# A linear attention block: outputs finished by ScalarE and GpSimd instead of ScalarE ahead and VectorE

## The chip, the cores and the metric

The kernel runs on one core of a Trainium2 chip. The metric is the device time of one execution in microseconds (us); the kernel before has a median of 1424.74 us over three runs. Engines are named as in the profile: PE is TensorE's matmul, DVE is VectorE, ACT is ScalarE, POOL is GpSimd, SP is SyncE, which issues nearly all transfers.

## The reference

For each of 16 images of 256 channels and 4096 positions: a group norm, a linear attention with ReLU, a projection, a batch norm as scale and bias per channel, and the input added back.

```python
q, k, v = relu(w_q @ gn(x)), relu(w_k @ gn(x)), w_v @ gn(x)
kv  = k^T [v, 1]                       # summed over all positions of the image
out = q kv[:, :-1] / (q kv[:, -1] + EPS)
y   = w_proj @ out
x + (y - bn_mean) * scale + bn_beta    # scale = gamma / sqrt(var + eps)
```

## The kernel before

An image is cut into 8 chunks of 512 positions, 128 chunks in all, and a chunk into two units. The kernel has no scheduler: each engine has its own written-out loop over steps `s` (one per chunk) and over `i` in 0, 1, so over halves numbered 2s + i. All loops follow the same numbering and are tied by semaphores. Fp32 values are split into a high and a low f16 part, so each product takes three matmuls.

In half u TensorE runs `keys(u)`, `sums(u - 1)`, (in one half of sixteen) `product`, then `queries` of a chunk QLAG = 10 steps back, and at the end `outputs(output_at[u])`, a unit 12 steps back. In all halves but the last 28, `output_at[half]` is half - 24. `outputs` writes PSUM bank 6 or 7 and waits until the result before last in it has been read.

What the other engines do for a half, in their order:

- ScalarE: `q_hi` (L358) scales the queries of the half before, `k_hi` (L339) makes khi, in even halves `split_hi` (L333) writes the high part of the next chunk's normalised input, in odd halves `add_bias` (L343) adds the channel's bias to x of a later output in place; then `q_relu` (L349).
- VectorE: `denominators` (L544, L547; tiny, they release q_hi), `finish` (L563: output = PSUM times scale plus x with bias), `k_lo` (L539), `q_lo` (L553), in odd halves `channel_stats` (L488) of a chunk to come.
- GpSimd: for each chunk `normalise` (L300, two instructions) and `split_lo` (L305). It is tied to nothing else: `normalise` of the next chunk comes as soon as `split_lo` of this one is done.
- SyncE: store, two transposing transfers and a load for each chunk.

At an image's boundary (first half of a new image, called half 0 below) the sums of the image that ended leave PSUM: ScalarE `sums_out` (L369), VectorE L568, L570, L571 (ksr) and then L574 (the low part, bx). `sums` of the new image, run in half 1, waits for L574. In halves 11, 12 and 13 of an image VectorE also carries the three stages of `group_stats` of the next image (L503 to L510, L516 to L525, L530 to L775); `normalise` of the next image's first chunk, in half 14, waits for the third.

Of the kernel before, what the change touches and what calls it, by code (L numbers as in the profile page):

```python
# [7 lines left out]
ALU = mybir.AluOpType  # L8
ACT = mybir.ActivationFunctionType
AX = mybir.AxisListType.X  # L10

P = 128
# [7 lines left out]
def attention_program(nc, x, w_qkv, w_proj, gamma, beta, bn_mean, bn_var, out):  # L20
    B, C, HH, WW = x.shape
    N = HH * WW
    H = C // P
    PER = C // GROUPS
    CH = 512
    NCH = N // CH
# [10 lines left out]
    NC = NCH * B  # L37
    QLAG = NCH + 2
    OLAG = NCH + 4
    LEAD = NCH + 3  # L40
    XR = 3 * NCH
# [6 lines left out]
    output_at = {}  # L48
    half = 2 * OLAG
# [12 lines left out]
    with ctx:  # L62
        def sb(name, shape, dt=F32):
            return ctx.enter_context(nc.sbuf_tensor(name, shape, dt))

        def sem(name):
            return ctx.enter_context(nc.semaphore(name))

        xs = sb("xs", [P, XR, H, CH])
        xsp = sb("xsp", [P, SR, 2, H, CH], F16)  # L70
        xn = sb("xn", [P, H, CH])
        xt = sb("xt", [P, 2, 2, H, CB, TP], F16)
        khi = sb("khi", [P, 2, 2, C], F16)
        klo = sb("klo", [P, 2, 2, C], F16)
# [126 lines left out]
        s_qlo = sem("s_qlo")  # L201
        s_qt = [sem(f"s_qt{k}") for k in range(2)]
        s_o = sem("s_o")
        s_xb = sem("s_xb")
        s_out = sem("s_out")

        SMALL_LOADS = 4
# [76 lines left out]
        @block.gpsimd  # L284
        def _(pool):
            nc.gpsimd.memset(ident[:, :], 0.0).then_inc(s_id, 1)
            pool.wait_ge(s_id, 1)
            nc.gpsimd.affine_select(out=ident[:, :], in_=ident[:, :], compare_op=ALU.not_equal, fill=1.0,
                                    base=0, pattern=[[-1, P]], channel_multiplier=1).then_inc(s_id, 1)
            pool.wait_ge(s_rrm, 1)  # L290
            nc.gpsimd.partition_all_reduce(rall[:, :], rrm[:, :], P, bass.bass_isa.ReduceOp.max
                                           ).then_inc(s_rall, 1)

            def normalise(g):
                b = g // NCH
                pool.wait_ge(s_norm, b + 1)
                if g:
                    pool.wait_ge(s_xlo, g)
                for h in range(H):
                    nc.gpsimd.tensor_scalar(xn[:, h, :], xs[:, g % XR, h, :], gneg[:, b % 2, h:h + 1],  # L300
                                            grstd[:, b % 2, h:h + 1], ALU.add, ALU.mult).then_inc(s_xn, 1)

            def split_lo(g):
                pool.wait_ge(s_xhi, g + 1)
                nc.gpsimd.tensor_tensor(xsp[:, g % SR, 1], xn[:, :, :], xsp[:, g % SR, 0], ALU.subtract  # L305
                                        ).then_inc(s_xlo, 1)

            for g in range(NC):
                normalise(g)
                split_lo(g)  # L310

        @block.scalar
        def _(act):
# [24 lines left out]
                    act.wait_ge(s_sum, u - 1)  # L338
                A.activation(khi[:, u % 2], ps_k(u), ACT.Relu).then_inc(s_khi, 1)  # L339

            def add_bias(g):
                for h in range(H):
                    A.activation(xs[:, g % XR, h, :], xs[:, g % XR, h, :], ACT.Identity,  # L343
                                 bias=obias[:, h:h + 1], scale=1.0).then_inc(s_xb, 1)

            def q_relu(u):
                act.wait_ge(s_q, u + 1)
# [34 lines left out]

            group_std(0)
            split_hi(0)
            for s in range(NC + OLAG):
                for i in range(2):
                    u = 2 * s + i
                    uq = 2 * (s - QLAG) + i
                    if 0 <= uq - 1 < 2 * NC:
                        q_hi(uq - 1)  # L390
                    if u < 2 * NC:
                        k_hi(u)
                    if i == 0 and s + 1 < NC:
                        split_hi(s + 1)
                    if s and s % NCH == 0 and s <= NC and i == 0:
                        sums_out(s // NCH - 1)
                        queries_weights(s // NCH - 1)
                    if s == 0 and i == 0:
                        act.wait_ge(s_wt, 3)
                        A.activation(pvt[:, 0], ps_two(7), ACT.Copy, scale=SPLIT).then_inc(s_wthi, 1)  # L400
                    if i == 1 and 0 <= s - 2 < NC:
                        if s == 2:
                            act.wait_ge(s_consts, 1)
                        add_bias(s - 2)
                    if i == 1 and s % NCH == NCH - 2 and s + 2 < NC:
                        group_std(s // NCH + 1)
                    if s > 2 and s % NCH == 2 and s <= NC + 2 and i == 0:
                        product_hi(s // NCH - 1)
                    if 0 <= uq < 2 * NC:
                        q_relu(uq)  # L410

        @block.vector
        def _(dve):
# [142 lines left out]
                                                  ALU.mult, ALU.subtract)  # L556
                last.then_inc(s_qlo, 1)

            def finish(u):
                g, h = divmod(u, 2)  # L560
                dve.wait_ge(s_o, u + 1)
                dve.wait_ge(s_xb, u + 1)
                V.scalar_tensor_tensor(xs[:, g % XR, h, :], ps[:, 6 + h, :], oscale[:, h:h + 1],  # L563
                                       xs[:, g % XR, h, :], ALU.mult, ALU.add).then_inc(s_out, 1)

            def sums_out(b):
                dve.wait_ge(s_sum, 2 * NCH * (b + 1))
                V.tensor_scalar(ksum[:, :], ps[:, 0:H, P], TINY, 1.0 / SPLIT, ALU.max, ALU.mult).then_inc(s_ksum, 1)  # L568
# [39 lines left out]
            for s in range(HALVES // 2 + 1):  # L608
                for i in range(2):
                    u = 2 * s + i  # L610
                    uq = 2 * (s - QLAG) + i - 1
                    uo = output_at.get(u - 1, -1)
                    if 0 <= uq < 2 * NC:
                        denominators(uq)
                    if 0 <= uo < 2 * NC:
                        finish(uo)
                    if u < 2 * NC:
                        k_lo(u)
                    if 0 <= uq < 2 * NC:
                        q_lo(uq)  # L620
                    if s == 0 and i == 0:
                        vectors()
                        channel_stats(NCH)
                        projection_lo()
                    if s == 0 and i == 1:
                        channel_stats(NCH + 1)
                    if s and s % NCH == 0 and s <= NC and i == 0:
                        sums_out(s // NCH - 1)
                        queries_weights(s // NCH - 1)
                    if s > 2 and s % NCH == 2 and s <= NC + 2 and i == 0:  # L630
                        product_lo(s // NCH - 1)
                    if i == 1 and s + LEAD - 1 < NC:
                        channel_stats(s + LEAD - 1)
                    if i == 1 and s % NCH == NCH - 3 and s + 3 < NC:
                        stages = list(group_stats(s // NCH + 1))
                    if stages:
                        stages.pop(0)()

        @block.tensor
        def _(pe):  # L640
# [64 lines left out]
            def outputs(u):  # L705
# [4 lines left out]
                if i == 0:  # L710
                    pe.wait_ge(s_qt[g % 2], 16 * (g // 2 + 1))
                if u >= 2:
                    pe.wait_ge(s_out, u - 1)
                at = slice(i * P, (i + 1) * P)
                for h in range(H):
                    q_high, q_low = turned(g)[:, 0, h, :], turned(g)[:, 1, h, :]
# [5 lines left out]
            def product(b):  # L722
                pe.wait_ge(s_by, 16 * (b + 1))
                if b == 0:
                    pe.wait_ge(s_pvlo, 1)
                else:
                    pe.wait_ge(s_out, 2 * (NCH * (b + 1) + 2 - OLAG))
                kxt = by[:, b % 2, 0]
                for h in range(H):
                    for i in range(H):  # L730
# [65 lines left out]
```

## Time and profile before

| | |
|---|---|
| median of three runs | 1424.74 us (1422.83 to 1425.78) |
| profiled execution, its own time | 1423.89 us |
| its span | 1422.1 us |
| PE busy | 97% of the span |
| DVE, ACT, POOL busy | 70%, 62%, 33% |
| granted TensorE clock | 0.997 |

The span is the time between the first and the last instruction of the profiled execution; its own time is 1.8 us longer. A half takes TensorE 5.24 us in the middle of the run. PE's busy time has modelled ends, so that a matmul of 0.27 us in the records starts 0.11 us after the one before it.

### The profile page before, as it was taken

The numbers are of one execution on the slowest core, as the hardware profiler recorded it, in microseconds if no ns is written. First come the engines' busy times: TensorE is split into PE (matmuls) and PEld (weight loads), VectorE is DVE, ScalarE is ACT, GpSimd is POOL, SyncE is SP. The second block draws the span as 40 slices with busy tenths as digits, with TensorE's granted clock in tenths as the row PEclk, the third lists the DMA queues.
The fourth block names the chain that finished last, engine by engine and source line by source line (L and its number), as shares of the span: only waits on it lengthen the run. The fifth ranks groups of instructions, "written<-read, shape, count | busy, mean of one in ns | idle before, by whom it ended". The sixth has DMA issues, their size and how long they took to land.

```text
span 1422.1 us, 29272 instructions
## 1 busy us (share of the span) xinstructions
PE 1377.9 (97%) x10964; PEld 1071.7 (75%) x10964; DVE 992.0 (70%) x2242; ACT 885.9 (62%) x2278; POOL 473.3 (33%) x391
## 2 busy tenths in 40 slices
PE   3889999999999999999999999999999999999998
PEld 2778777777777777777777777777777777777764
DVE  5557867677686776867677686776867677675476
ACT  2456666656666666666656666666666656666664
POOL 2553333324333333333324333333333324333100
PEclk9999999999999999999999999999999999999999
DMA  6788998989999898998989888998998989876678
GB/s 207 148 175 182 208 204 198 211 199 204 205 200 214 192 222 194 207 209 195 213 199 212 202 195 213 185 228 195 208 211 193 213 195 218 197 161 146 139 169 202
DMA packets 637181, 279.80 MB, mean 197 GB/s; under 512 B 570992, under 2 KB 571248, under 8 KB 637040
## 3 DMA queue, kind: packets, MB, share of 16 engines
q1 hardware_dynamic: 635680, 277.66, 87.8%
q8 instruction: 87, 1.43, 0.4%
q10 hardware_dynamic: 1360, 0.27, 0.1%
q14 instruction: 54, 0.44, 0.1%
HBM read 68.16 MB, written 67.11 MB: 95 GB/s over the span
## 4 chain that ended last, share of the span: by engine, by line
PE 86%; ACT 1%; DVE 1%; issue 0%; ACTq 0%; DVEq 0%
PE ps L700 7%; PE ps L702 7%; PE ps L701 7%; PE ps L717 7%; PE ps L719 7%; PE ps L718 7%; PE ps L682 7%; PE ps L683 7%; PE ps L684 7%; PE ps L663 7%; PE ps L665 7%; PE ps L664 7%; PE ps L732 0%; PE ps L733 0%; PE ps L734 0%; ACT ps L349 0%
## 5 line engine op out<-in xcount | busy, mean ns | idle before, releaser
L305 POOL TENSOR_TENSOR xsp<-xn,xsp 128x1024 f16<-128x1024 f32 x128 | 272.1, 2126 | 719.2 <-ACT xsp L333 719.2
L358 ACT ACTIVATE late<-ps,rden 128x256 f16<-128x256 f32 x512 | 214.5, 470 | 258.1 <-DVE rden L547 258.1
L539 DVE SCALAR_TENSOR_TENSOR klo<-ps,khi 128x512 f16<-128x512 f32 x256 | 177.0, 691 | 245.7 <-ACT khi L339 245.3
L663 PE MATMUL ps<-wkh,xsp 128*128 128x256 f16 x1024 | 280.5, 274 | 12.1 <-POOL xsp L305 12.1
L682 PE MATMUL ps<-xt,khi 128*128 128x258 f16 x1024 | 280.8, 274 | 8.0 <-DVE klo L539 5.7
L684 PE MATMUL ps<-xt,klo 128*128 128x258 f16 x1024 | 281.8, 275 | 0.0
L700 PE MATMUL ps<-by,xsp 128*128 128x256 f16 x1024 | 278.8, 272 | 2.7 <-DVE late L553 2.7
L664 PE MATMUL ps<-wkl,xsp 128*128 128x256 f16 x1024 | 280.5, 274 | 0.0
L665 PE MATMUL ps<-wkh,xsp 128*128 128x256 f16 x1024 | 280.4, 274 | 0.0
L683 PE MATMUL ps<-xt,khi 128*128 128x256 f16 x1024 | 279.7, 273 | 0.0
L702 PE MATMUL ps<-by,xsp 128*128 128x256 f16 x1024 | 279.1, 273 | 0.0
L701 PE MATMUL ps<-by,xsp 128*128 128x256 f16 x1024 | 279.0, 272 | 0.0
L349 ACT ACTIVATE ps<-ps 128x256 f32<-128x256 f32 x512 | 192.1, 375 | 125.1 <-PE ps L702 125.1
L300 POOL TENSOR_SCALAR xn<-xs,gneg,grstd 128x512 f32<-128x512 f32 x256 | 200.1, 791 | 129.2 <-DVEq L533 109.4
L553 DVE SCALAR_TENSOR_TENSOR late<-ps,rden,late 128x256 f16<-128x256 f32 x512 | 222.0, 475 | 7.0 <-ACT late L358 7.0
L339 ACT ACTIVATE khi<-ps 128x512 f16<-128x512 f32 x256 | 152.8, 597 | 72.3 <-PE ps L665 70.5
L563 DVE SCALAR_TENSOR_TENSOR xs<-ps,oscale,xs 128x512 f32<-128x512 f32 x256 | 191.7, 749 | 3.7 <-PE ps L719 3.7
L544 DVE TENSOR_SCALAR lifted<-den,deps 128x2 f32<-128x2 f32 x256 | 100.4, 392 | 119.0 <-ACT ps L349 116.3
L717 PE MATMUL ps<-late,mt 128*128 128x512 f16 x480 | 181.9, 379 | 0.0
L718 PE MATMUL ps<-late,mt 128*128 128x512 f16 x480 | 181.9, 379 | 0.0
L719 PE MATMUL ps<-late,mt 128*128 128x512 f16 x480 | 181.9, 379 | 0.0
L343 ACT ACTIVATE xs<-xs,obias 128x512 f32<-128x512 f32 x256 | 170.4, 720 | 0.0
(101 smaller groups left out, 1808.9 us busy)
## 6 DMA issues: line engine op xcount, KB each, us to landing
xs<-in_x SPq DMA_DIRECT2D x128, 512.0 KB, 4.5
out<-xs SPq DMA_DIRECT2D x127, 512.0 KB, 3.2
xt<-xsp SPq DMA_TRANSPOSE x128, 4.9
late<-late SPq DMA_TRANSPOSE x120, 4.6
late<-in_L_conv_w_qkv SPq DMA_DIRECT2D x1, 768.0 KB, 5.3
out<-xs SPq DMA_DIRECT2D x2, 256.0 KB, 3.0
late<-in_L_conv_w_proj ACTq DMA_DIRECT2D x1, 256.0 KB, 5.5
by<-bx SPq DMA_TRANSPOSE x16, 4.9
```

The source lines that it names most:

```text
L663: T.matmul(k_out, x_hi[:, h, at], wkh[:, h, :], start=(h == 0), stop=False)
L664: T.matmul(k_out, x_hi[:, h, at], wkl[:, h, :], start=False, stop=False)
L665: last = T.matmul(k_out, x_lo[:, h, at], wkh[:, h, :], start=False, stop=(h == H - 1))
L682: T.matmul(ps_sum(h), kh, ones, start=(first and n == 0), stop=False)
L683: T.matmul(ps_sum(h)[:, :, 0:P], kh, lo, start=False, stop=False)
L684: last = T.matmul(ps_sum(h), kl, ones, start=False, stop=(final and n == 1))
L700: T.matmul(q_out, x_hi[:, h, at], wq[:, 0, h, :], start=(h == 0), stop=False)
L701: T.matmul(q_out, x_hi[:, h, at], wq[:, 1, h, :], start=False, stop=False)
L702: last = T.matmul(q_out, x_lo[:, h, at], wq[:, 0, h, :], start=False, stop=(h == H - 1))
L717: T.matmul(ps[:, 6 + i, :], mt[:, b % 2, h, 0, at], q_high, start=(h == 0), stop=False)
L718: T.matmul(ps[:, 6 + i, :], mt[:, b % 2, h, 0, at], q_low, start=False, stop=False)
L719: last = T.matmul(ps[:, 6 + i, :], mt[:, b % 2, h, 1, at], q_high, start=False, stop=(h == H - 1))
```

## The change

Biases are no longer added to x ahead, and VectorE has no `finish`. ScalarE reads the output from PSUM, with scale and bias in one instruction, into a new buffer `y` of one chunk, and GpSimd adds x to it. The semaphore `s_y` tells that ScalarE has read the bank, `s_out` that GpSimd has added. TensorE waits for `s_y`, the store for `s_out`.

```diff
+        y = sb("y", [P, H, CH])
...
-            for g in range(NC):
-                normalise(g)
-                split_lo(g)
+            def add_input(u):
+                g, h = divmod(u, 2)
+                pool.wait_ge(s_y, u + 1)
+                if h == 0:
+                    pool.wait_ge(s_xlo, g + 1)
+                nc.gpsimd.tensor_tensor(xs[:, g % XR, h, :], y[:, h, :], xs[:, g % XR, h, :], ALU.add
+                                        ).then_inc(s_out, 1)
+
+            normalise(0)
+            split_lo(0)
+            for half in range(HALVES + 1):
+                s, i = divmod(half, 2)
+                if half - 1 in output_at:
+                    add_input(output_at[half - 1])
+                if i == 0 and s + 1 < NC:
+                    normalise(s + 1)
+                    split_lo(s + 1)
...
-            def add_bias(g):
-                for h in range(H):
-                    A.activation(xs[:, g % XR, h, :], xs[:, g % XR, h, :], ACT.Identity,
-                                 bias=obias[:, h:h + 1], scale=1.0).then_inc(s_xb, 1)
+            def finish(u):
+                g, h = divmod(u, 2)
+                if u == 0:
+                    act.wait_ge(s_consts, 1)
+                act.wait_ge(s_o, u + 1)
+                if g:
+                    act.wait_ge(s_out, u - 1)
+                A.activation(y[:, h, :], ps[:, 6 + h, :], ACT.Identity, bias=obias[:, h:h + 1],
+                             scale=oscale[:, h:h + 1]).then_inc(s_y, 1)
...
+                    if u - 1 in output_at:
+                        finish(output_at[u - 1])
                     if 0 <= uq - 1 < 2 * NC:
                         q_hi(uq - 1)
...
-            def finish(u):
-                g, h = divmod(u, 2)
-                dve.wait_ge(s_o, u + 1)
-                dve.wait_ge(s_xb, u + 1)
-                V.scalar_tensor_tensor(xs[:, g % XR, h, :], ps[:, 6 + h, :], oscale[:, h:h + 1],
-                                       xs[:, g % XR, h, :], ALU.mult, ALU.add).then_inc(s_out, 1)
...
-                    if 0 <= uo < 2 * NC:
-                        finish(uo)
...
-                    pe.wait_ge(s_out, u - 1)
+                    pe.wait_ge(s_y, u - 1)
...
-                    pe.wait_ge(s_out, 2 * (NCH * (b + 1) + 2 - OLAG))
+                    pe.wait_ge(s_y, 2 * (NCH * (b + 1) + 2 - OLAG))
```

GpSimd's row in the middle of the run, before (L300 is `normalise`, L305 `split_lo`):

```order
L300 TENSOR_SCALAR xn<-xs,gneg,grstd 128x512 x2
L305 TENSOR_TENSOR xsp<-xn,xsp 128x1024
L300 TENSOR_SCALAR xn<-xs,gneg,grstd 128x512 x2
L305 TENSOR_TENSOR xsp<-xn,xsp 128x1024
L300 TENSOR_SCALAR xn<-xs,gneg,grstd 128x512 x2
```

The same place in the change (L301 is `normalise`, L306 `split_lo`, L314 `add_input`; of the two additions between, the first belongs to the odd half and the second to the even half whose `normalise` follows):

```order
L306 TENSOR_TENSOR xsp<-xn,xsp 128x1024
L314 TENSOR_TENSOR xs<-y,xs 128x512 x2
L301 TENSOR_SCALAR xn<-xs,gneg,grstd 128x512 x2
L306 TENSOR_TENSOR xsp<-xn,xsp 128x1024
L314 TENSOR_TENSOR xs<-y,xs 128x512 x2
```

`normalise` of a chunk, which stood right behind `split_lo` of the one before, now stands behind two additions, the second of which needs the output that TensorE ends as this half begins.

ScalarE's row at an image's boundary, before (from the last odd half of one image; L369 and L375 read the sums and the weights into bx):

```order
L358 ACTIVATE late<-ps,rden 128x2x128 x2
L339 ACTIVATE khi<-ps 128x512
L343 ACTIVATE xs<-xs,obias 128x512 x2
L349 ACTIVATE ps,den<-ps 128x256 x2
L358 ACTIVATE late<-ps,rden 128x2x128 x2
L339 ACTIVATE khi<-ps 128x512
L333 CAST xsp<-xn 128x1024
L369 ACTIVATE bx<-ps,rks 128x2x128 x2
L375 ACTIVATE bx<-wnq,ksr 128x2x128 x2
L349 ACTIVATE ps,den<-ps 128x256 x2
```

And in the change (L363 is the new `finish`, L378 `q_hi`, L354 `k_hi`, L348 `split_hi`, L369 `q_relu`, L389 and L395 the two of bx):

```order
L354 ACTIVATE khi<-ps 128x512
L369 ACTIVATE ps,den<-ps 128x256 x2
L363 ACTIVATE y<-ps,obias,oscale 128x512
L378 ACTIVATE late<-ps,rden 128x2x128 x2
L354 ACTIVATE khi<-ps 128x512
L348 CAST xsp<-xn 128x1024
L389 ACTIVATE bx<-ps,rks 128x2x128 x2
L395 ACTIVATE bx<-wnq,ksr 128x2x128 x2
L369 ACTIVATE ps,den<-ps 128x256 x2
L363 ACTIVATE y<-ps,obias,oscale 128x512
```

The two additions of biases in an odd half are gone, and one reading of an output stands at the head of each half, ahead of `q_hi`.

## Rows read from the trace of the kernel before

**Rows 1.** The page: an engine's busy time, then groups of instructions (count, busy, mean ns, idle before)

```profile
PE 1377.9 (97%) x10964; PEld 1071.7 (75%) x10964; DVE 992.0 (70%) x2242; ACT 885.9 (62%) x2278; POOL 473.3 (33%) x391
...
L305 POOL TENSOR_TENSOR xsp<-xn,xsp 128x1024 f16<-128x1024 f32 x128 | 272.1, 2126 | 719.2 <-ACT xsp L333 719.2
...
L343 ACT ACTIVATE xs<-xs,obias 128x512 f32<-128x512 f32 x256 | 170.4, 720 | 0.0
```

**Rows 2.** Busy time in one stretch: length, each engine's us, clock, DMA share, GB/s

```profile
600.00:682.00 82.00, 82.00 (x663) 64.31 (x661) 59.30 (x135) 52.17 (x135) 28.46 (x24) 1.00 0.94 206
```

**Rows 3.** Timeline, all engines, one boundary: start, us, engine, line, what, idle before

```profile
584.13 0.27 PE L663 MATMUL ps<-wkh,xsp 128*128 128x256 f16 x1
...
586.11 0.60 ACT L339 ACTIVATE khi<-ps 128x512 f16<-128x512 f32 x1
586.59 1.05 ACT L333 CAST xsp<-xn 128x1024 f16<-128x1024 f32 x1
586.74 0.69 DVE L539 SCALAR_TENSOR_TENSOR klo<-ps,khi 128x512 f16<-128x512 f32 x1 [0.73 <-ACT khi L339]
...
587.72 2.13 POOL L305 TENSOR_TENSOR xsp<-xn,xsp 128x1024 f16<-128x1024 f32 x1 [5.29 <-ACT xsp L333]
...
588.39 1.47 DVE L571 TENSOR_TENSOR ksr<-ksum,rho 128x2 f32<-128x2 f32 x1
...
589.37 0.27 PE L663 MATMUL ps<-wkh,xsp 128*128 128x256 f16 x1
...
589.79 0.86 DVE L574 SCALAR_TENSOR_TENSOR bx<-ps,rks,bx 128x256 f16<-128x256 f32 x2
...
590.71 0.28 PE L682 MATMUL ps<-xt,khi 128*128 128x258 f16 x1
```

**Rows 4.** Timeline, halves 12 to 15 of the next image (half 12 begins at 648.38, half 16 at 669.34)

```profile
649.30 0.23 DVE L544 TENSOR_SCALAR lifted<-den,deps 128x2 f32<-128x2 f32 x1
...
652.10 2.12 POOL L305 TENSOR_TENSOR xsp<-xn,xsp 128x1024 f16<-128x1024 f32 x1 [7.27 <-ACT xsp L333]
...
652.51 1.77 DVE L516 TENSOR_TENSOR gdev<-cst_t,gexp 128x32 f32<-128x32 f32 x1
...
655.53 0.22 DVE L544 TENSOR_SCALAR lifted<-den,deps 128x2 f32<-128x2 f32 x1
...
656.72 0.60 ACT L339 ACTIVATE khi<-ps 128x512 f16<-128x512 f32 x1
...
661.03 1.52 POOL L300 TENSOR_SCALAR xn<-xs,gneg,grstd 128x512 f32<-128x512 f32 x2 [6.80 <-DVEq L533]
...
663.82 2.12 POOL L305 TENSOR_TENSOR xsp<-xn,xsp 128x1024 f16<-128x1024 f32 x1 [1.27 <-ACT xsp L333]
...
664.54 1.42 DVE L544 TENSOR_SCALAR lifted<-den,deps 128x2 f32<-128x2 f32 x1 [0.23 <-ACT ps L349]
```

**Rows 5.** Timeline of GpSimd and VectorE at the start of the run

```profile
36.57 1.51 POOL L300 TENSOR_SCALAR xn<-xs,gneg,grstd 128x512 f32<-128x512 f32 x2 [0.18 <-POOL xsp L305]
...
36.87 0.47 DVE L473 TENSOR_TENSOR bs<-bs,bn 128x2 f32<-128x2 f32 x1
37.38 0.21 DVE L474 TENSOR_TENSOR bs<-bs,bn 128x2 f32<-128x2 f32 x1
37.62 0.47 DVE L475 TENSOR_TENSOR obias<-bn,bs 128x2 f32<-128x2 f32 x1
```

**Rows 6.** Timeline: a wait of TensorE at a boundary, its last waits, the last output

```profile
164.66 0.28 PE L682 MATMUL ps<-xt,khi 128*128 128x258 f16 x1 [0.76 <-DVE bx L574]
...
1365.75 0.27 PE L732 MATMUL ps<-pvt,by 128*128 128x256 f16 x1 [1.64 <-DVE xs L563]
...
1376.94 0.28 PE L700 MATMUL ps<-by,xsp 128*128 128x256 f16 x1 [0.59 <-DVE late L553]
...
1409.96 0.38 PE L717 MATMUL ps<-xsp,mt 128*128 128x512 f16 x1 [1.35 <-DVE xs L563]
...
1417.93 0.75 DVE L563 SCALAR_TENSOR_TENSOR xs<-ps,oscale,xs 128x512 f32<-128x512 f32 x1 [0.54 <-PE ps L719]
```

More of the change, by code:

```diff
@@ L203, in attention_program @@
         s_o = sem("s_o")
-        s_xb = sem("s_xb")
+        s_y = sem("s_y")
         s_out = sem("s_out")
@@ L384, in _ @@
             split_hi(0)
-            for s in range(NC + OLAG):
+            for s in range(HALVES // 2 + 1):
                 for i in range(2):
@@ L400, in _ @@
                         A.activation(pvt[:, 0], ps_two(7), ACT.Copy, scale=SPLIT).then_inc(s_wthi, 1)
[L401 to L404, printed above, removed]
                     if i == 1 and s % NCH == NCH - 2 and s + 2 < NC:
@@ L611, in _ @@
                     uq = 2 * (s - QLAG) + i - 1
-                    uo = output_at.get(u - 1, -1)
                     if 0 <= uq < 2 * NC:
                         denominators(uq)
-                    if 0 <= uo < 2 * NC:
-                        finish(uo)
                     if u < 2 * NC:
```

## The prediction

> **What bounds the kernel now.** I read the page first, for shares: PE 97%, VectorE 70%, ScalarE 62%, GpSimd 33% [rows 1]. Then the stretches, to see whether TensorE ever waits in the middle: in 600 to 682 us it is busy 82.00 of 82.00 us at full clock [rows 2]; the waits lie in the first 92 us, at 165 and behind 1357. So VectorE's 192 us of `finish` are work beside TensorE, and taking them away gains nothing by itself. The question is only whether some wait that now ends just in time will end late. The timeline shows where that is nearest, an image's boundary [rows 3]. Half 0 begins at 584.13, half 1 at 589.37, so a half is 5.24 us; `keys` of half 1 last 1.31, and `sums` could start at 590.68. They start at 590.71, behind the last bx of VectorE (589.79 + 0.86 = 590.65). That chain has no slack at all.
>
> **The chain at the boundary, from rows 3.** Call K the start of khi (L339) after the start of its half; here K = 586.11 - 584.13 = 1.98. `split_hi` starts at K + 0.48 and `split_lo` on GpSimd at K + 1.61, lasting 2.13 to K + 3.74. VectorE does klo at K + 0.63, q_lo, then ksr (L571) at K + 2.28. That instruction on 2 elements takes 1.47 us and ends 0.01 after `split_lo`: it waits for GpSimd. Then bx ends at K + 4.54 and TensorE starts at K + 4.6 = 6.58, against 6.55 when it is free. So: whatever moves K at a boundary moves TensorE, one to one.
>
> **What the change does to GpSimd's order.** Before, `normalise` of the next chunk is done half a chunk ahead. Now it waits for an addition, that for ScalarE's reading of an output, and that for TensorE, which ends this output as the half begins. Prices: the new reading lies between a 512 wide relu out of PSUM (0.60, L339 [rows 3]) and one with a bias out of SBUF (0.72, L343 [rows 1]); I take 0.70, as it has scale and bias. An addition of 512 lies between one `normalise` instruction (half of 1.52, 0.76 [rows 4]) and a whole `split_lo` (2.13, if nearly all were fixed cost); I take half a `split_lo`, 1.07, since it too is a two-input operation. Then in each even half: reading 0.20 to 0.90 (TensorE's result is seen 0.2 late), addition 0.99 to 2.06, `normalise` 2.06 to 3.58, `split_hi` not before 3.64, `split_lo` 4.8 to 6.9.
>
> In ordinary halves this costs nothing: `keys` of the next chunk need `split_lo` at 10.5. The denominators (L544) of an even half will be held by `split_lo` until 1.7 in the odd half, as L544 is held for 1.42 at 664.54 until the `split_lo` of 663.82 ends [rows 4]. From there, with the same steps (q_hi 0.26 behind L544's end, khi 0.73 later, klo, q_lo, statistics): odd halves have K = 2.7, their L544 comes at 0.64 of the next half, before the addition at 0.99, and even halves have K = 1.8. khi is needed only so that klo (K + 1.38) is there at 6.55. This repeats, with no wait of TensorE. A boundary met in this state would even gain: `split_hi` would stand still until 3.64, `split_lo` until 4.8, and ksr at 1.83 + 2.28 = 4.1 would run free.
>
> **But halves 11 to 13 carry the group statistics.** Their first stage sits ahead of L544 of half 12. Before, that L544 began at 649.30 - 648.38 = 0.92 [rows 4], with khi of half 11 at its earliest, 1.31 + 0.2 = 1.5; now khi is at 2.7, so L544 at 2.1 (the stage's last step waits for the addition until 2.06, just in time). K(12) = 2.1 + 1.18 = 3.3, `split_hi` 3.77, `split_lo` 4.9 to 7.05. The second stage starts at 3.3 + 2.02 = 5.3 and is held until 7.05, as L516 was held by the `split_lo` of 652.10 [rows 4]. Behind `split_lo` now stands an addition (7.05 to 8.12), which was not there; it holds the later steps of the stage (L519) until its end. L544 comes at 8.74, which is 3.50 in half 13; before it was 655.53 - 653.62 = 1.9. So K(13) = 4.7, before 656.72 - 653.62 = 3.1. TensorE does not wait yet: klo is there at 6.07 of 6.55. The third stage, `normalise` in half 14 (before 661.03 - 658.86 = 2.2, now 3.8) and its `split_hi` all go 1.6 later. By the steps of before, K of the boundary is K(13) - 1.1: it was 3.1 - 1.1 = 2.0, as measured, and becomes 3.58.
>
> **Price of a boundary.** ksr at 5.87 finds `split_lo` at work (5.2 to 7.3); `sums` start at 3.58 + 4.60 = 8.18 instead of 6.55: 1.63 us. Lower bound of the collision: if K is only a little over 2.5, `split_hi` starts at 3.64, `split_lo` ends at 6.9, TensorE starts at 7.8: 1.23. Upper: the L544 in half 0, which I have at 2.4 just as `normalise` starts, is held by its first instruction: K = 4.3, 2.4 us. Of the boundaries, that after the first image has no outputs ahead of it, and the last two have no statistics of chunks to come in the way, so 13 count: 21.2 us (16 to 31). The waits of before at these places go: 0.76 at 165 us [rows 6] and 0.03 at thirteen others [rows 3], -1.15.
>
> **The end**, where a half is only queries and outputs (2.6 us). The `product` no longer waits for VectorE's finish behind a ScalarE that was held up by biases (1.64 [rows 6]): step by step it comes 1.4 earlier. ScalarE's reading now stands ahead of q_hi: q_hi goes 0.55 later, which shows only at the wait behind a half without outputs (0.59 [rows 6]), three times: +1.65. The wait of 1.35 at 1409.96, where finish stood behind q_lo, shrinks by 1.0. The last output costs 0.70 + 1.07 + 0.1 instead of 0.75 [rows 6]: +1.1. Sum +0.3. GpSimd's 1.07 stays below the 1.295 of an output there. At the start of the run there are no outputs; the biases gone from ScalarE there stood in front of no wait.
>
> **Sum.** 1423.89 + 21.2 - 1.15 + 0.3 = 1444.2 for an execution like the profiled one. The runs' median lies 0.85 above that one, so 1445.0.
>
> **A rule against a row.** When VectorE's small instruction comes just after a GpSimd instruction has begun, does it wait? L474 starts at 37.38, 0.05 behind the second `normalise` instruction (36.57 + 0.75 = 37.32), and takes 0.21; L475, 0.30 behind, takes 0.47 and ends with it; L473 got in between the first and the second [rows 5]. So there is a small gap at each start, and I used it twice. The Trainium skill (SBUF — State Buffer, Who interferes with whom) says that of such a pair whoever issues first gets the shared pair of ports for the whole instruction and the other fully blocks. By it L474 would have waited; the row shows that it didn't. The sum is 1444.2 by the row and 1467.6 by the rule (rival 1).
>
> **Rivals.**
> 1. *Holding from the first moment.* Then L544 in half 12 waits for the first instruction of `normalise` (to 2.8), and the addition behind `split_lo` holds the whole second stage: K(13) = 6.0. klo is 0.8 late in half 13 and 0.3 in half 14, and the boundary pays 2.35: 3.4 x 13 = 44.6, so 1423.9 - 0.85 + 44.6 = 1467.6. For it: L475. Against: L474.
> 2. *The other side: no boundary gets late.* It decides at K = 2.5 in half 0, below which `split_hi` still waits for `normalise` and ksr is free. It needs statistics that aren't held behind `split_lo`, an L544 in half 13 at 2.4 rather than 3.5. For it: VectorE has 0.75 us less in each half, and the chain has many steps which I may have too late. Against: finish ran beside q_hi and khi, and VectorE still stood idle 0.73 behind it [rows 3]. Time: 1423.9 - 1.15 + 0.3 = 1423.1, or 1423.9 with the median's 0.85.
> 3. *The addition is mostly fixed cost*, 2.1 us. Every `split_lo` is 1.06 later, the odd halves collide too, TensorE waits some 5 us an image (a guess from rival 1's 3.4 plus 1.06 and more) and 0.8 for each of the last 8 outputs: 1423.9 + 13 x 5 + 6.4, about 1495.
> 4. *Faster*: rival 2 with the end's gains and without its losses, 1423.9 - 1.15 - 1.4 - 1.0 = 1420.3.
>
> **How the numbers follow.** What can be told from no change is 0.2%, 2.8 us. Chances: my forecast 0.55 (its own range 1439 to 1455), rival 1 0.20, rival 2 0.16, rival 3 0.05, rival 4 0.04. Slower 0.80, same 0.16, faster 0.04. The range has to reach from rival 2 (1423) to rival 1 with a little over its sum (1470); rivals 3 and 4 stay outside.
>
> **What the profile after would show.** The reading of y at about 0.70 and the addition near 1.07. A `split_lo` starting 4.8 into an even half. TensorE with no wait in ordinary halves, and one wait of 1.2 to 2.4 us per image before the `sums` of half 1, put down to bx, while ksr shows over 1 us. khi of half 13 at 4.7. If that wait is missing, rival 2; if `sums` also waits for klo in halves 14 and 15, rival 1. What would make me wrong besides: a collision a tenth of a microsecond off, since several starts lie that near each other.

## The result and the profile after

The changed kernel takes 1464.36 us (four runs, 1463.74 to 1464.79), the kernel before on the same chip 1423.9. The ratio is 1.0282 (1.0265 to 1.0300): 2.8% slower. The forecast was 1445.0 in 1423 to 1470, so the direction is right and the time lies in the range, but the added time is +40 us where the sum had +21. The time lies outside the forecast's own range, 1439 to 1455; the stated range holds it only because it was drawn to take in rival 1, whose sum was 1467.6.

The page of the changed kernel, to be read against [rows 1]:

```profile
PE 1383.2 (95%) x10964; PEld 1068.3 (73%) x10964; DVE 898.7 (61%) x1986; ACT 895.5 (61%) x2278; POOL 786.6 (54%) x647
...
L314 POOL TENSOR_TENSOR xs<-y,xs 128x512 f32<-128x512 f32 x256 | 324.1, 1266 | 447.4 <-ACT y L363 447.3
...
L562 DVE TENSOR_SCALAR lifted<-den,deps 128x2 f32<-128x2 f32 x256 | 169.8, 663 | 103.5 <-ACT ps L369 98.6
L363 ACT ACTIVATE y<-ps,obias,oscale 128x512 f32<-128x512 f32 x256 | 197.7, 773 | 53.4 <-PE ps L727 53.3
L301 POOL TENSOR_SCALAR xn<-xs,gneg,grstd 128x512 f32<-128x512 f32 x256 | 194.4, 769 | 28.1 <-DVEq L551 26.0
```

GpSimd has 313 us more to do, and VectorE 93 less, where `finish` alone was 192: much of the rest came back as longer small instructions. The addition takes 1.266 us (I had 1.07) and the reading that makes y 0.773 (0.70). The row to stop at is L562, the denominators: an instruction on 2 elements with a mean of 663 ns. Undisturbed it takes 0.22 [rows 4]; in the kernel before its line was

```profile
L544 DVE TENSOR_SCALAR lifted<-den,deps 128x2 f32<-128x2 f32 x256 | 100.4, 392 | 119.0 <-ACT ps L349 116.3
```

So it is held more often now, and for longer.

The same stretch view for 82.90 us of the changed kernel, to be read against [rows 2] (length, PE, PEld, DVE, ACT, POOL, clock, DMA share, GB/s), and TensorE's waits over the run (total us, times, longest):

```profile
584.50:667.40 82.90, 80.39 (x644) 62.35 (x642) 52.53 (x115) 52.05 (x134) 45.59 (x38) 1.00 0.90 200
```

```profile
PE ps L690 <- DVE bx L585: 23.3, 14, 1.8
PE ps L690 <- DVE klo L557: 16.1, 29, 4.0
...
PE ps L708 <- DVE late L571: 4.6, 4, 1.2
```

The granted clock is 1.00 in both stretches, so the clock has no part in it. TensorE is idle 2.51 of 82.90 us, and the waits are of two kinds: 14 behind bx, each ahead of a boundary's `sums` (L690 is what L682 was before), and 29 behind klo, where the kernel before had 2.

The timeline of the changed kernel shows where they lie. Half 12 begins at 577.57, half 13 at 582.81, half 14 at 588.05, half 15 at 594.16, the next image's half 0 at 599.73 and half 1 at 604.97:

```profile
577.77 0.78 ACT L363 ACTIVATE y<-ps,obias,oscale 128x512 f32<-128x512 f32 x1 [0.44 <-PE ps L727]
578.62 1.27 POOL L314 TENSOR_TENSOR xs<-y,xs 128x512 f32<-128x512 f32 x1 [3.21 <-ACT y L363]
579.61 0.32 DVE L528 TENSOR_SCALAR gexp<-gsum 128x32 f32<-128x32 f32 x1
579.88 1.52 POOL L301 TENSOR_SCALAR xn<-xs,gneg,grstd 128x512 f32<-128x512 f32 x2
579.96 0.70 DVE L562 TENSOR_SCALAR lifted<-den,deps 128x2 f32<-128x2 f32 x1
581.62 0.60 ACT L354 ACTIVATE khi<-ps 128x512 f16<-128x512 f32 x1
583.24 2.12 POOL L306 TENSOR_TENSOR xsp<-xn,xsp 128x1024 f16<-128x1024 f32 x1 [1.85 <-ACT xsp L348]
583.65 1.76 DVE L534 TENSOR_TENSOR gdev<-cst_t,gexp 128x32 f32<-128x32 f32 x1
585.32 1.26 POOL L314 TENSOR_TENSOR xs<-y,xs 128x512 f32<-128x512 f32 x1
585.45 1.19 DVE L535 TENSOR_TENSOR gsq<-gdev 128x32 f32<-128x32 f32 x1
587.66 0.22 DVE L562 TENSOR_SCALAR lifted<-den,deps 128x2 f32<-128x2 f32 x1
588.84 0.60 ACT L354 ACTIVATE khi<-ps 128x512 f16<-128x512 f32 x1
590.22 0.28 PE L690 MATMUL ps<-xt,khi 128*128 128x258 f16 x1 [0.69 <-DVE klo L557]
595.80 0.27 PE L690 MATMUL ps<-xt,khi 128*128 128x258 f16 x1 [0.16 <-DVE klo L557]
603.45 0.60 ACT L354 ACTIVATE khi<-ps 128x512 f16<-128x512 f32 x1
605.11 2.13 POOL L306 TENSOR_TENSOR xsp<-xn,xsp 128x1024 f16<-128x1024 f32 x1 [1.16 <-ACT xsp L348]
605.47 0.15 DVE L579 TENSOR_SCALAR ksum<-ps 128x2 f32<-128x2 f32 x1
605.65 0.17 DVE L581 RECIPROCAL rks<-ksum 128x2 f32<-128x2 f32 x1
605.74 1.52 DVE L582 TENSOR_TENSOR ksr<-ksum,rho 128x2 f32<-128x2 f32 x1
607.17 0.86 DVE L585 SCALAR_TENSOR_TENSOR bx<-ps,rks,bx 128x256 f16<-128x256 f32 x2
608.10 0.28 PE L690 MATMUL ps<-xt,khi 128*128 128x258 f16 x1 [1.65 <-DVE bx L585]
```

Follow it from the top. The addition begins when y is there and ends at 579.88. `normalise` begins in that moment. L562 is recorded 0.08 later and ends at 580.66, when the first of `normalise`'s two instructions is over (0.76 of 1.52). khi is then at 581.62, 4.05 into half 12. In half 13's first stretch L534 ends with `split_lo`, and L535, recorded 0.13 behind the start of the addition, ends with the addition at 586.6. L562 is at 587.66, khi at 588.84: K(13) = 588.84 - 582.81 = 6.03. klo is late for `sums` in half 14 and once more in half 15, and at the boundary ksr, 1.52 us long, runs into `split_lo` at 605.11 and makes bx late. Two other small instructions (L579 and L581) run in the midst of the same `split_lo` in 0.15 and 0.17 us: not every small instruction is held.

How much a wait costs: the idle times are 0.69, 0.16 and 1.65, in sum 2.50, but the three halves are 0.87, 0.32 and 1.82 longer than 5.24, in sum 3.01. A matmul recorded with 0.28 us is otherwise followed by the next 0.11 after its start, so each stop costs 0.17 more than its idle time. The image's period is 88.20 us and was 85.20.

**The whole difference.** At the first boundary that has outputs ahead of it (the row at 164.66 in [rows 6]) the changed kernel is 2.44 us behind, at the last such boundary, which the kernel before reaches at 1187.11 us, it is 38.36 behind: 35.9 for twelve images, 2.99 each. The last 2.5 come behind it: 1.0 in the last image, nearly all of it a wait for klo, and 1.5 at the end. In sum 40.9, the difference of the spans (1463.0 and 1422.1). The end of the changed kernel, against [rows 6]:

```profile
1398.08 0.28 PE L708 MATMUL ps<-by,xsp 128*128 128x256 f16 x1 [1.03 <-DVE late L571]
1404.42 0.27 PE L740 MATMUL ps<-pvt,by 128*128 128x256 f16 x1 [0.96 <-ACT y L363]
1416.30 0.28 PE L708 MATMUL ps<-by,xsp 128*128 128x256 f16 x1 [1.20 <-DVE late L571]
...
1450.00 0.38 PE L725 MATMUL ps<-xsp,mt 128*128 128x512 f16 x1 [0.57 <-ACT y L363]
...
1457.96 0.78 ACT L363 ACTIVATE y<-ps,obias,oscale 128x512 f32<-128x512 f32 x1 [0.52 <-PE ps L727]
```

### The profile page after: what moved, and what is told of

Same layout as the page of the kernel before. It is cut to its first block and busy times, and to the rows that moved or that the text cites. A ratio compares the mean times of both kernels' runs of the same rounds, so it can differ in the third digit from the quotient of the medians.

```text
span 1463.0 us, 29399 instructions
## 1 busy us (share of the span) xinstructions
PE 1383.2 (95%) x10964; PEld 1068.3 (73%) x10964; DVE 898.7 (61%) x1986; ACT 895.5 (61%) x2278; POOL 786.6 (54%) x647
## 5 line engine op out<-in xcount | busy, mean ns | idle before, releaser
L314 POOL TENSOR_TENSOR xs<-y,xs 128x512 f32<-128x512 f32 x256 | 324.1, 1266 | 447.4 <-ACT y L363 447.3
L378 ACT ACTIVATE late<-ps,rden 128x256 f16<-128x256 f32 x512 | 213.8, 469 | 257.7 <-DVE rden L565 257.7
L306 POOL TENSOR_TENSOR xsp<-xn,xsp 128x1024 f16<-128x1024 f32 x128 | 272.2, 2127 | 184.4 <-ACT xsp L348 184.4
L690 PE MATMUL ps<-xt,khi 128*128 128x258 f16 x1024 | 280.2, 274 | 40.8 <-DVE bx L585 23.3
L369 ACT ACTIVATE ps<-ps 128x256 f32<-128x256 f32 x512 | 191.9, 375 | 77.6 <-PE ps L710 75.4
L562 DVE TENSOR_SCALAR lifted<-den,deps 128x2 f32<-128x2 f32 x256 | 169.8, 663 | 103.5 <-ACT ps L369 98.6
L363 ACT ACTIVATE y<-ps,obias,oscale 128x512 f32<-128x512 f32 x256 | 197.7, 773 | 53.4 <-PE ps L727 53.3
L301 POOL TENSOR_SCALAR xn<-xs,gneg,grstd 128x512 f32<-128x512 f32 x256 | 194.4, 769 | 28.1 <-DVEq L551 26.0
L348 ACT CAST xsp<-xn 128x1024 f16<-128x1024 f32 x128 | 133.9, 1046 | 87.5 <-POOL xn L301 87.5
```

What stands on the lines that cost most here:

```text
L314: nc.gpsimd.tensor_tensor(xs[:, g % XR, h, :], y[:, h, :], xs[:, g % XR, h, :], ALU.add).then_inc(s_out, 1)
L690: T.matmul(ps_sum(h), kh, ones, start=(first and n == 0), stop=False)
```

## The experiments

The first theory, A, was that of the prediction. GpSimd's new order makes `split_lo` late, and through the statistics of halves 11 to 13 khi of the boundary. Against it stood that the additions themselves hold VectorE (B), and that ScalarE's reading ahead of q_hi delays it (C). Where the expectations name their theories otherwise, they say so themselves.

**Order alone.** VectorE finishes the outputs as before. GpSimd has no additions, but `normalise` waits for the output for which it waits in the change:

```diff
-            for g in range(NC):
-                normalise(g)
-                split_lo(g)
+            normalise(0)
+            split_lo(0)
+            for s in range(NC - 1):
+                if 2 * s - 1 in output_at:
+                    pool.wait_ge(s_out, output_at[2 * s - 1] + 1)
+                normalise(s + 1)
+                split_lo(s + 1)
```

> The kernel before with one thing added: in each even half GpSimd's normalise waits until VectorE has finished the output of the half before. No additions on GpSimd, no reading on ScalarE. Theory A (order: normalise goes late, so split_lo starts near 4.8 to 5 in an even half and holds the group statistics and ksr): waits of TensorE at each boundary of 1.2 to 1.7 us, 13 times, 1440 to 1446 us. Theory B (what costs is that GpSimd's additions hold VectorE's small instructions) and theory C (ScalarE's reading ahead of q_hi): no change, 1424.

Measured 1433.48 us, 1.0067 (1.0052 to 1.0082), against 1424.28: +9 us. A boundary in the timeline of this kernel (half 15 begins at 583.40, half 0 at 588.64, half 1 at 593.88):

```profile
584.25 2.13 POOL L305 TENSOR_TENSOR xsp<-xn,xsp 128x1024 f16<-128x1024 f32 x1 [1.16 <-ACT xsp L337]
...
584.98 1.43 DVE L548 TENSOR_SCALAR lifted<-den,deps 128x2 f32<-128x2 f32 x1 [1.31 <-ACT ps L353]
...
591.77 1.52 POOL L300 TENSOR_SCALAR xn<-xs,gneg,grstd 128x512 f32<-128x512 f32 x2 [5.38 <-DVE xs L567]
...
594.05 0.14 DVE L575 TENSOR_TENSOR ksr<-ksum,rho 128x2 f32<-128x2 f32 x1
...
594.45 2.13 POOL L305 TENSOR_TENSOR xsp<-xn,xsp 128x1024 f16<-128x1024 f32 x1 [1.16 <-ACT xsp L337]
594.78 0.88 DVE L578 SCALAR_TENSOR_TENSOR bx<-ps,rks,bx 128x256 f16<-128x256 f32 x2 [0.59 <-ACT bx L373]
...
595.71 0.28 PE L686 MATMUL ps<-xt,khi 128*128 128x258 f16 x1 [0.35 <-DVE bx L578]
```

The tie alone is enough to make a boundary late, and it does it with khi at K = 3.11. But ksr takes 0.14 here: it comes before `split_lo`, and so the price is 0.5 us and not the 1.2 that the rule of the prediction gives for this K. Nor does it come by the path of theory A: khi of halves 11 to 13 is within 0.11 of where it was (the table below), and the lateness begins in half 15, where the later `split_lo` holds L548 until 3.01 into the half; before it was 1.86.

The tie costs 9 us. That isn't the whole price of a late `normalise`: with the tie it begins 1.06 into an ordinary even half, in the change 2.30, and before it was done half a chunk ahead. What the full lateness costs without additions was not run.

**Additions of 8 columns.** The order and the waits of the change, short additions. x is added back in 8 of the 512 columns of a unit only.

```diff
-                nc.gpsimd.tensor_tensor(xs[:, g % XR, h, :], y[:, h, :], xs[:, g % XR, h, :], ALU.add
+                nc.gpsimd.tensor_tensor(xs[:, g % XR, h, 0:8], y[:, h, 0:8], xs[:, g % XR, h, 0:8], ALU.add
```

> The changed kernel with additions of 8 elements instead of 512 (x is added back in 8 of 512 columns only), all waits and the order kept. Theory A: split_lo ends 1.1 earlier, but the second stage of the statistics is still held to its end; khi of half 13 at about 4.3, boundary waits of 1.2 to 1.4 us and none in halves 14 and 15: about 1441. Theory B: near the kernel before, 1425. Theory C: no change from the changed kernel, 1464.

Measured 1430.03 us, 1.0048 (1.0033 to 1.0063), against 1424.28: +6. The short addition takes 0.20 us. ScalarE's readings are all there, in their place ahead of q_hi, so theory C falls, and the length of the additions decides over the remaining 34 us. It does so in two ways that this run doesn't separate: a short addition holds VectorE for less time, and `normalise` behind it begins 1.25 into an ordinary even half instead of 2.30.

**`normalise` first.** In an even half `normalise` of the next chunk stands ahead of the addition, and `split_lo` behind it:

```diff
+                if i == 0 and s + 1 < NC:
+                    normalise(s + 1)
                 if half - 1 in output_at:
                     add_input(output_at[half - 1])
                 if i == 0 and s + 1 < NC:
-                    normalise(s + 1)
                     split_lo(s + 1)
```

> The changed kernel with normalise put ahead of the addition in each even half (normalise, addition, split_lo); full additions. Theory A alone: order as before, so about 1426 (before plus some 2 at the end). Theory B: still held at L562 of half 13 (by the addition at 1.05 to 2.31) and again at the boundary, K = 3.5 there, 1.55 us per boundary: about 1446. Theory C: 1464.

Measured 1446.11 us, 1.0151 (1.0134 to 1.0168): B. At 7 of the 12 boundaries from the third to the fourteenth K(12) is back at 2.20, near the 2.11 of before, and still K(13) is 4.14. (At the other five K(12) is 3.31, for a reason that the next kernels show.) What makes K(13) late stands in the timeline of a half 13 that begins at 664.22:

```profile
665.28 1.27 POOL L314 TENSOR_TENSOR xs<-y,xs 128x512 f32<-128x512 f32 x1 [0.37 <-ACT y L364]
665.44 1.15 DVE L538 TENSOR_SCALAR gexp<-gsum 128x32 f32<-128x32 f32 x1
...
687.86 0.28 PE L691 MATMUL ps<-xt,khi 128*128 128x258 f16 x1 [1.20 <-DVE bx L586]
```

L538, 0.18 us undisturbed, ends with the addition at 666.6, and the boundary behind it is 1.2 us late. Additions that make no `normalise` wait still cost 22 us, and the rows show them holding VectorE.

**`normalise` first, and additions let in by VectorE.** Besides, an addition now waits in even halves for the reciprocals and in odd halves for khi, after which VectorE has no small instruction in view:

```diff
+                    if i == 0 and 0 < half - 2 * QLAG:
+                        pool.wait_ge(s_rden, min(half - 2 * QLAG, 2 * NC))
+                    if i == 1 and half < 2 * NC:
+                        pool.wait_ge(s_khi, half + 1)
```

> As e3, and each addition also waits: in even halves for the reciprocals of the half (L565), in odd halves for khi of the half, so that it starts where VectorE wants the shared port for nothing. Theories A and B together: no wait of TensorE at boundaries beyond 0.1 us, 1424 to 1427. Theory A alone: the same as e3. Theory C: 1464.

Measured 1426.92 us (ten runs), 1.0017 (1.0008 to 1.0027), against 1424.28: 37 of the 40 us are gone, with all additions on GpSimd and all readings on ScalarE. Its stretch, and an addition at a boundary, let in by the reciprocals:

```profile
600.00:682.00 82.00, 82.00 (x662) 64.18 (x660) 47.70 (x119) 53.03 (x137) 46.96 (x40) 1.00 0.95 207
```

```profile
669.98 1.27 POOL L314 TENSOR_TENSOR xs<-y,xs 128x512 f32<-128x512 f32 x1 [0.30 <-DVE rden L570]
```

TensorE is busy in all of the 82 us, as in [rows 2], beside a GpSimd that is busy for 47. (What is left at a boundary, 0.11 us, is too short to show as idle time.) So GpSimd's load isn't the cause; the moment at which its instructions run is.

**One wait at a time.** The order of the kernel just shown with the wait of the odd halves only (first), or that of the even halves only (second):

```diff
+                    if i == 1 and half < 2 * NC:
+                        pool.wait_ge(s_khi, half + 1)
```

> e3 (normalise first, 1446) with the wait for khi in odd halves alone; in even halves additions start as soon as y is there. Chain theory (what costs is a hold that pushes khi of half 13 late, from which the boundary's khi and so TensorE follow; the first one is the addition of half 12's output held against L562 in odd half 13): khi of half 13 back at 3.1 after the half's start, no boundary wait, 1427 as e4. Sum theory (each hold costs for itself, even and odd alike): half of the 20 us back, about 1436.

```diff
+                    if i == 0 and 0 < half - 2 * QLAG:
+                        pool.wait_ge(s_rden, min(half - 2 * QLAG, 2 * NC))
```

> e3 with the wait for the reciprocals in even halves alone; in odd halves additions start as soon as y is there. Chain theory: L562 of half 13 still held to 2.3, khi of half 13 at 3.5, of the boundary at 2.4, so 0.45 us per boundary, about 1433. Sum theory: about 1436.

Measured 1429.24 us, 1.0032 (1.0021 to 1.0043), and 1438.32, 1.0104 (1.0090 to 1.0117), against 1423.99. The wait in odd halves alone gives 17 of the 19 us between 1446 and 1427, that in even halves 8. With the first, TensorE waits for bx only 4 times in the run, twice early in it and twice later, where K(12) is 3.32 and not 2.20. The timeline shows what differs in half 12, first at a boundary in time, then at a late one:

```profile
564.90 0.23 DVE L565 TENSOR_SCALAR lifted<-den,deps 128x2 f32<-128x2 f32 x1
564.95 1.30 POOL L314 TENSOR_TENSOR xs<-y,xs 128x512 f32<-128x512 f32 x1 [1.27 <-ACT y L366]
...
650.22 1.34 DVE L565 TENSOR_SCALAR lifted<-den,deps 128x2 f32<-128x2 f32 x1
650.26 1.27 POOL L314 TENSOR_TENSOR xs<-y,xs 128x512 f32<-128x512 f32 x1 [1.27 <-ACT y L366]
```

The denominators and the addition start within 0.05 us of each other. Where VectorE gets through, the addition is 0.03 longer; where it doesn't, it stands until the addition ends, and that boundary is 1.1 us late. With `normalise` first and no wait the same pair goes both ways, and its five late K(12) are those at which L563, the denominators there, is held. Part of the second kernel stays open: its K(0) is 3.01 where I expected 2.4.

**The waits in the order of the change.** The additions wait as above, but `normalise` stands behind them:

```diff
                 if half - 1 in output_at:
+                    if i == 0 and 0 < half - 2 * QLAG:
+                        pool.wait_ge(s_rden, min(half - 2 * QLAG, 2 * NC))
+                    if i == 1 and half < 2 * NC:
+                        pool.wait_ge(s_khi, half + 1)
                     add_input(output_at[half - 1])
                 if i == 0 and s + 1 < NC:
                     normalise(s + 1)
                     split_lo(s + 1)
```

> The changed kernel's own order (addition, then normalise) with the two waits of e4. Theory A (order) says that a wait in front of the addition delays normalise further: khi of half 13 at about 5, boundary waits of some 2 us, 1445 to 1460. If the holds by additions were all (theory B), it would fall to e4's 1427.

Measured 1486.06 us, 1.0437 (1.0422 to 1.0451): slower than the change itself, which neither theory expected. The boundary of this kernel, half 0 of which begins at 697.46:

```profile
703.34 1.51 POOL L301 TENSOR_SCALAR xn<-xs,gneg,grstd 128x512 f32<-128x512 f32 x2
704.88 1.04 ACT L352 CAST xsp<-xn 128x1024 f16<-128x1024 f32 x1 [1.51 <-POOL xn L301]
...
706.34 0.88 DVE L589 SCALAR_TENSOR_TENSOR bx<-ps,rks,bx 128x256 f16<-128x256 f32 x2 [1.13 <-ACT bx L393]
...
707.27 0.28 PE L694 MATMUL ps<-xt,khi 128*128 128x258 f16 x1 [2.09 <-DVE bx L589]
```

A wait on VectorE moves `normalise` too, ScalarE stands 1.51 us before `split_hi`, and bx, queued behind `split_hi` on ScalarE, comes late. At four of its boundaries something is added: the granted clock falls for some 3 us, and half 1 lasts 9.17 us instead of 7.50. One of them, in the view of a stretch (length, PE, PEld, DVE, ACT, POOL, clock, DMA share, GB/s):

```profile
618.00:621.00 3.00, 3.00 (x17) 2.11 (x16) 1.57 (x6) 1.63 (x4) 1.01 (x1) 0.52 0.83 156
```

That is four times 1.67, 6.7 of the 62 us. So the same two waits are worth -19 us in one order and +22 in the other, 15 without the clock: what they do depends on what is queued behind them.

**Which halves matter.** The order and the waits of the kernel at 1427 in halves 0 and 11 to 15 of each image and those of the change in the others (first), then the reverse (second). `early` is true where the order and the waits of 1427 hold:

```diff
+                early = (half % 16 in (0, 11, 12, 13, 14, 15))
...
```

> GpSimd's order and waits of e4 in halves 11 to 15 and 0 of each image alone, the changed kernel's in the ten others. Chain theory: the ordinary halves hand over khi of half 11 at 2.8 instead of 1.5, so the first stage ends later, split_lo still holds the second; khi of half 13 at 4.3, of the boundary at 3.2, 1.25 us per boundary: about 1442. Spread theory (ordinary halves cost as much as these): ten sixteenths of the 38 us remain, about 1450. If only what happens in these six halves counts: 1427.

```diff
+                early = not (half % 16 in (0, 11, 12, 13, 14, 15))
...
```

> The opposite: e4's order and waits in the ten ordinary halves, the changed kernel's in halves 11 to 15 and 0. Chain theory: khi of half 13 at 4.4, at the boundary the addition and then normalise hold L562 until 3.1, khi at 4.3, 2.3 us per boundary: about 1454. Spread theory: six sixteenths of the 38 us, about 1441. If only what happens in these six halves counts: 1464.

Measured 1443.53 us, 1.0136 (1.0121 to 1.0151), and 1455.65, 1.0223 (1.0206 to 1.0240). Mending six halves gives back 21 of 37 us, mending the ten ordinary ones 9. Both times lie near what was expected of the chain of the prediction (1442 and 1454). The six halves that carry the group statistics and the boundary count for more than the ten others; but the state in which ordinary halves hand over, khi of half 11 at 2.87 instead of 1.59, is a part of it, since the sums of the two gains don't make up the whole. From the second kernel, half 12:

```profile
662.35 1.34 DVE L570 TENSOR_SCALAR lifted<-den,deps 128x2 f32<-128x2 f32 x1
662.39 1.27 POOL L314 TENSOR_TENSOR xs<-y,xs 128x512 f32<-128x512 f32 x1 [3.98 <-ACT y L371]
```

Here the small instruction is recorded 0.04 before the addition and is held to its end all the same, as in the late rows above.

**The end by VectorE.** The kernel at 1427 with the last 12 chunks finished by VectorE and their biases added ahead by ScalarE, as in the kernel before (an excerpt):

```diff
...
+                    if BY_DVE <= output_at.get(u - 1, -1):
+                        finish(output_at[u - 1])
...
```

> e4 with the last 24 outputs (12 chunks) made as before: biases added ahead by ScalarE (one step earlier than before), finish on VectorE. All of the reference is computed. If the end of the changed kernel costs what its trace shows (waits of 1.2 instead of 0.6 behind three halves without outputs, 1.27 + 0.78 instead of 0.75 behind the last), 2 to 3 us less than e4: 1424, no better than the kernel before by more than 1 us. If e4's 2.6 us over the kernel before come from the middle, no change from e4.

Measured 1425.43 us (eleven runs), 1.0010 (1.0001 to 1.0019), against 1423.99. Against their own kernels before, 2.6 us have become 1.4, so the end is about half of what was left, and the two intervals overlap. The other half fits the boundaries: half 1 lasts 5.37 to 5.38 us at each of them where it lasted 5.26 to 5.28, 0.11 at 12 of them or 1.3 us. No version with outputs on ScalarE and GpSimd came out below the kernel before.

**All of them in one table.** K is the start of khi after the start of its half, read from the timeline of each kernel at one image's boundary near 600 or 690 us; 5.24 is an undisturbed half. Where a kernel's boundaries differ, one kind is shown. The boundary of the wait in odd halves is one of its two late ones; for `normalise` first it is the commoner kind, and the other five have 1.59, 3.31, 5.30, 3.71 and a half 1 of 7.00, with halves 14 and 15 longer by 0.13 and 0.33; for the waits in the order of the change K(11) to K(13) are higher by up to 0.5 at most boundaries, and four have the half 1 of 9.17.

| kernel | us over before | K(11) | K(12) | K(13) | K(0) | half 1 | ksr |
|---|---|---|---|---|---|---|---|
| before | 0 | 1.51 | 2.11 | 3.10 | 1.97 | 5.26 | 1.47 |
| change | 40 | 2.85 | 4.06 | 6.05 | 3.72 | 7.06 | 1.51 |
| order alone | 9 | 1.61 | 2.22 | 3.15 | 3.11 | 5.76 | 0.14 |
| additions of 8 columns | 6 | 1.80 | 2.40 | 3.39 | 2.28 | 5.62 | 1.50 |
| normalise first | 22 | 1.59 | 2.20 | 4.14 | 3.32 | 6.61 | 1.46 |
| the same, both waits | 3 | 1.59 | 2.20 | 3.18 | 2.07 | 5.37 | 1.47 |
| wait in odd halves only | 5 | 1.59 | 3.32 | 4.29 | 3.20 | 6.49 | held |
| wait in even halves only | 14 | 1.59 | 2.21 | 4.14 | 3.01 | 6.30 | held |
| waits, order of the change | 62 | 3.46 | 4.06 | 5.30 | 5.32 | 7.50 | 0.14 |
| six halves mended | 20 | 2.87 | 3.48 | 4.46 | 3.39 | 6.68 | held |
| ten halves mended | 32 | 1.59 | 3.31 | 5.38 | 3.73 | 7.08 | held |

At the boundaries of the table where ksr is held, `sums` of half 1 are late by K(0) + 4.60 - 6.55 to within 0.06 us. The rule and, in brackets, the length of half 1 less 5.24: 0.33 (0.38) with the short additions, then 1.06 (1.06), 1.25 (1.25), 1.37 (1.37), 1.44 (1.44), 1.77 (1.82) and 1.78 (1.84). Where ksr is free, the price is lower than the rule's: 0.52 for 1.16 and, at the boundary shown, 2.26 for 3.37.

## Why the prediction was right in direction and half in size

**The bound and the chain at the boundary held.** VectorE's 192 us of `finish` were worth nothing by themselves: the best version without any of them is 2.6 us slower than before. TensorE waits in no ordinary half, and khi there is at 2.85 and 1.99 (forecast 2.7 and 1.8), `split_lo` at 4.98 (4.8). The one wait that was forecast is there, behind bx, with ksr at 1.52 us, at all 13 boundaries that the sum counted, and the rule K + 4.60 against 6.55 fits the later kernels in which ksr is held.

**The step that failed is the use of a small gap at the start of a GpSimd instruction.** From L474 [rows 5], recorded 0.05 us behind a start and not held, I took it that L544 of half 12 (L562 now) would pass at 2.1, and that the first steps of the second stage would pass between `split_lo` and the addition. Both were held. L562 starts at 2.39 and not at 2.1, since reading and addition are 0.27 longer together, which puts it 0.08 behind `normalise`'s start instead of 0.04 (2.10 and 2.06); and it takes 0.70 instead of 0.22. So K(12) is 4.05 and not 3.3 (0.29 + 0.48). The second stage loses three terms against the forecast L544 at 8.74: `split_lo` ends 0.7 later, the addition starts with it and is 0.2 longer, and as L535 is held at its start instead of L538 later, 0.46 of steps remain behind the addition (1.08 from 586.58 to 587.66, where I had 0.62). Less roundings that is 10.09 for 8.74, and K(13) 6.03 for 4.7.

What that cost in the change: klo comes too late in halves 14 and 15, by 0.87 and 0.32 us, which I had excluded. That those waits would mean rival 1 stands in the prediction. The term of the boundary itself was nearly right, 1.82 for 1.63. By the prediction's rule K(13) - 1.1 = 4.93 should have been the K of the boundary; it is 3.72, and I put the difference to TensorE, which by standing still for 1.19 in halves 14 and 15 gave the others that much (4.93 - 1.19 = 3.74). So 13 x 1.63 = 21.2 becomes 13 x 3.01 = 39.1.

**Rival 1** had this course: 4.0 and 6.0 for K(12) and K(13), 0.8 and 0.3 for klo. Only its boundary was too dear, 2.35 for 1.82, as it held L544 of half 0 too. The Trainium skill (SBUF — State Buffer, Who interferes with whom) has the rule of it, that whoever issues first gets the shared pair for the whole instruction; the trace after agrees, L562 0.70 and L535 1.19 instead of 0.2 each. L474 is no freak either. In the traces of all twelve kernels together, 20 of 20 small instructions with their inputs in SBUF, recorded up to 0.06 us behind the start of a `normalise` or a `split_lo`, pass, 17 of 17 at 0.08 and 0.09 are held, at 0.10 three of four pass, and all from 0.12 to 0.19 are held. So the row was true, and by the others like it an L562 at the forecast 0.04 would have passed. Both of my uses of it needed starts to be right to less than a tenth of a microsecond, with durations that I had taken from neighbours, and for that I gave the rule only 0.20.

**The addition's price** was mis-sized, 1.07 for 1.266, though inside its bounds. For such an instruction the Trainium skill (GPSIMD Engine Reference, Elementwise — side-by-side cycle accounting) states 4497 ns on 2048 elements, an estimate of 1.12 us for 512 in proportion; the trace has more.

**The end** costs 1.5 and not 0.3. The three waits behind halves without outputs cost 0.7 each more (forecast 0.55). The last output comes 1.37 later behind the last matmul (1.1), but the time behind that matmul grows by 0.86 only, as the store after it is shorter. The wait of 1.35 became 0.57, so it gave 0.8 back (1.0). `product`'s wait went from 1.64 to 0.96, and a wait of 1.03 stands before it at 1398.08 where there were two of 0.36 and 0.55; from the last boundary to `product` TensorE gains 0.7, where the forecast had 1.4.

**What isn't shown.** The causes don't add: tie 9, additions with `normalise` first 22, both together 40. Part of the difference may be that the tie delays `normalise` by less than the change does. For the rest I go by the K of the table, since a late K(12) puts the second stage where the addition holds more of it; no run separates these two inside one half. What decides between two instructions that start within 0.1 us of each other wasn't measured by itself: no run moves one start in small steps.

## What to carry to other kernels

Here moving work to GpSimd was paid by VectorE's smallest instructions, those with their inputs in SBUF: look at which of them stand on a chain to the bounding engine, and count each as held to the end of any GpSimd instruction that may run then. Where a forecast rests on an instruction slipping in by less than a tenth of a microsecond, work out both cases, and don't give most of the chance to the one that slips in. If the work has to be there, put what others wait for first, and let the rest wait for an event behind which VectorE wants nothing; the same waits in a queue with needed work behind them made it worse by 22 us.

## What the runs showed of the hardware

VectorE's `tensor_scalar` on 2 fp32 elements from SBUF, 0.22 us alone, was held to the end of a GpSimd instruction: 0.70 when recorded 0.08 after its start, and 1.34 when recorded 0.04 before it. L538 (32 elements) took 1.15 instead of 0.18. Recorded 0.04 or 0.05 before an addition, the denominators were held 20 times of 38. At such distances the order of two recorded starts doesn't tell which one waits.

Not held beside a busy GpSimd were VectorE's instructions with PSUM as an input, klo (0.67 to 0.69 in every kernel), L585 (0.86 to 0.88) and L579, and the `reciprocal` on 2 elements (L581, 0.17).

An addition of GpSimd took 1.26 to 1.27 us on 512 columns and 0.20 on 8, so its fixed part is at most 0.2.

TensorE's granted clock fell outside the first 90 us in two kernels only. With the waits in the order of the change it was 0.52 from 618 to 621 us, and so on at four of the boundaries, each time after TensorE had stood still for 2.09 us, with 0.82 in the half before; the same waits stand at other boundaries where it didn't fall. With the additions of 8 columns it was 0.51 from 167 to 170 us, after a wait of 1.94. Matmuls then start 0.21 us apart instead of 0.11, which is the lower level of the clock, 1.2 GHz for 2.4. In the change, where the waits at these boundaries are 1.65, it doesn't fall.
